# Axial convolution, two ConvLSTM layers and an inverted residual: x rounded ahead of the recurrence's weights, and a zero fill moved behind the hat function

### What is the reference?

```python
# layer 0: taps at fractional distances, linear interpolation between two neighbours
def _shift1d(x, s, axis):
    ...
    return (1 - frac) * gather(0) + frac * gather(1)
m = _axial_dw(x, wh_m, ww_m, r_m)
l = _axial_dw(x, wh_l, ww_l, r_l)
...
# layers 1 and 2: two scans over the rows, one from the top, one from the bottom
def step(carry, xr):
    h, c = carry
    inp = jnp.concatenate([xr, h], axis=1)
    gates = conv1d(inp, w_mid, 'SAME') + b          # width 3, 96 -> 192 channels
    i, f, g, o = jnp.split(gates, 4, axis=1)
    c2 = sigmoid(f) * c + sigmoid(i) * tanh(g)
    h2 = sigmoid(o) * tanh(c2)
    return ((h2, c2), h2)
...
x = _L0_conv_ref(x, ...)   # axial filters, gates by row and column
x = _L1_conv_ref(x, ...)   # recurrence, projection, norm, + x
x = _L2_conv_ref(x, ...)
x = _L3_conv_ref(x, ...)   # inverted residual
```

### What does the change do?

GpSimd's fill of the unused part of `hs` waits for the semaphore that VectorE raises with the finished hat function. In a recurrence, the rounding of the first two x rows stands before the rounding of the weights in VectorE's program; the third row's rounding stays where it was. The wait for the cleared buffers is now there twice, the second time without effect.

```diff
@@ axial_filters, block.gpsimd
                 pool.iota(disti[:, :], [[1, SPAN]], base=-(H - 1), channel_multiplier=0).then_inc(iota_done, 1)
                 pool.wait_ge(iota_done, 1)
 
+                pool.wait_ge(hat_ready, 1)
                 pool.memset(hs[32:64, H // 2:, :], 0.0).then_inc(zeroed, 1)
@@ lstm_scans, block.vector
                 for d in range(2):
                     f = far[d]
                     nc.vector.memset(cell[f:f + C, :], 0.0).then_inc(cells[d], 1)
+                def split_hi(t, r):
+
+                    dve.wait_ge(x_in[r], 16 * t - 16 * r + 32)
+                    if not (isinstance(t, int) and t < 2):
+
+                        for d in range(2):
+                            dve.wait_ge(x_spread[d][r], (t - r) * (SPREAD // 2))
+                            dve.wait_ge(x_lo[d], t - 1)
+                    nc.vector.tensor_copy(inner(x_rows(r, slice(0, K))), wide(xf[0:K, r, :])).then_inc(x_hi, 1)
+
+                dve.wait_ge(cleared, 3)
+                for r in range(2):
+                    split_hi(r, r)
                 dve.wait_ge(w_loaded, 32)
...
-                for r in range(3):
-                    split_hi(r, r % 2)
+                split_hi(2, 0)
                 with dve.Fori(0, H // 2 - 2) as k:
                     step(k)
```

More of the change, by code:

```diff
@@ L815, in _ @@
                         nc.vector.memset(begun[:, 6 * d + i:6 * d + i + 1], 0.0).then_inc(first, 1)
[L817 to L825, removed]
                 def step(k, more=2, last=False):
```

### What does the profiler show before the change?

One profiled execution on the slowest core, in us unless ns is written; L12 is line 12 of the kernel. 1 busy time (PEld: TensorE's weight loads), 2 busy tenths in 40 slices (PEclk: granted clock), 3 DMA queues, 4 the chain that ended last, 5 costly groups with the idle time before them and its releaser, 6 DMA issues. The chain is left out here.

```text
span 2011.8 us, 41164 instructions
## 1 busy us (share of the span) xinstructions
PE 1595.3 (79%) x13002; PEld 940.3 (47%) x13002; DVE 1479.1 (74%) x2699; ACT 1171.4 (58%) x2257; POOL 637.3 (32%) x577
## 2 busy tenths in 40 slices
PE   6979418888888888803888888888860899999997
PEld 5545215555555555302555555555520344444444
DVE  5548858888888888654888888888856766666666
ACT  1115207888888888642888888888853434444341
POOL 2010015555555555302555555555500000000000
PEclk9999659999999999856999999999985799999999
DMA  2759356666666666565666666666576011011100
GB/s 64 251 201 217 93 135 105 107 106 107 107 108 107 107 106 103 97 144 130 106 107 106 108 106 107 106 106 107 85 119 161 15 34 34 21 31 34 34 18 25
DMA packets 132266, 199.40 MB, mean 99 GB/s; under 512 B 28528, under 2 KB 47824, under 8 KB 131920
## 3 DMA queue, kind: packets, MB, share of 16 engines
q1 hardware_dynamic: 132176, 198.08, 52.8%
HBM read 73.72 MB, written 37.75 MB: 55 GB/s over the span
## 5 line engine op out<-in xcount | busy, mean ns | idle before, releaser
L719 PE MATMUL gates_l<-xh_l,w_l 128*112 128x512 f32 x3072 | 801.2, 410 | 124.4 <-ACT xh_l L756 124.2
L719 PEld LDWEIGHTS gates_l<-xh_l,w_l 128*112 128x112 f32 x3072 | 502.8, 176 | 421.9 <-issue 286.5
L683 POOL TENSOR_TENSOR xh_l<-hs,xh_l 48x512 fp32r<-48x512 f32 x252 | 299.9, 1190 | 444.8 <-ACT xh_l L756 444.8
L692 POOL TENSOR_TENSOR xh_l<-xf_l,xs_l 48x512 fp32r<-48x512 f32 x256 | 307.1, 1200 | 47.8 <-DVE xs_l L825 47.4
L719 PE MATMUL gates_l<-xc_l,w_l 128*112 128x512 f32 x512 | 164.9, 403 | 143.0 <-DMA xc_l<-xs_l 135.8
L849 DVE TENSOR_TENSOR hs<-gate_o_l,tanh_c_l 48x256 f32 (+1 forms) x512 | 193.3, 416 | 73.9 <-ACT tanh_c_l L785 70.1
L1289 PE MATMUL b_dw<-b_hid,b_diag 32*32 32x512 f32 x6840 | 235.5, 601 | 0.0
L785 ACT ACTIVATE tanh_c_l<-cell_l 48x256 f32<-48x256 f32 x512 | 158.1, 342 | 99.2 <-DVE cell_l L840 99.2
L775 ACT ACTIVATE gate_if_l<-gates_l 112x512 f32<-112x512 f32 x256 | 151.3, 591 | 105.0 <-PE gates_l L719 101.8
L840 DVE TENSOR_TENSOR cell_l<-keep_l,gates_l 48x512 f32<-48x512 f32 x256 | 178.5, 697 | 26.6
L836 DVE TENSOR_TENSOR gates_l<-gate_if_l,gates_l 48x512 f32<-48x512 f32 x256 | 178.4, 697 | 22.3 <-ACT gates_l L779 1.0
(11 more groups left out here) (150 smaller groups left out, 1457.0 us busy)
## 6 DMA issues: line engine op xcount, KB each, us to landing
xc_l<-xs_l SPq DMA_DIRECT2D x512, 99.0 KB, 3.0
xh_l<-xs_l SPq DMA_DIRECT2D x512, 66.0 KB, 2.4
xf_l<-rows SPq DMA_DIRECT2D x256, 96.0 KB, 2.2
hs<-rows SPq DMA_DIRECT2D x32, 384.0 KB, 9.9
rows<-hs SPq DMA_DIRECT2D x32, 384.0 KB, 5.1
xr<-in_x_rows SPq DMA_DIRECT2D x24, 256.0 KB, 2.7
xc<-in_x_cols SPq DMA_DIRECT2D x24, 256.0 KB, 2.9
mixed<-stage SPq DMA_DIRECT2D x24, 256.0 KB, 3.0
```

Of the source, the lines that this page charges most:

```text
L683: pool.tensor_tensor(inner(xh[n:n + C, d, 1 - s, LO, :]), whole, inner(xh[n:n + C, d, 1 - s, HI, :]).bitcast(F32), ALU.subtract).then_inc( ...
L692: pool.tensor_tensor(inner(xh[f:f + C, d, s, HI, :]), wide(xf[f:f + C, s, :]), inner(x_rows(s, slice(f, f + C))).bitcast(F32), ALU.subtrac ...
L719: return nc.tensor.matmul(ps[d][m][0:K, :], w[:, d, q, m, :], padded(tile)[:, :, lo:lo + W], start=first, stop=last)
```

### How fast was the old version?

| what | value |
|---|---|
| time, median of 3 runs | 2010.66 us (2002.27 to 2011.61) |
| the profiled execution's own time | 2013.56 us |
| its span | 2011.8 us |
| granted TensorE clock, mean of the span | 0.926 |
| TensorE busy | 1595.3 us (79%) |
| VectorE busy | 1479.1 us (74%) |
| ScalarE busy | 1171.4 us (58%) |
| GpSimd busy | 637.3 us (32%) |
| first matmul of the first stage | 16.59 us |
| first matmul of the first recurrence | 288.35 us |
| first matmul of the second recurrence | 933.88 us |

### Did it help?

Run time went down by 1.2%.

The kernel takes 1985.13 us (median of 5 runs, 1981.36 to 1990.09), against 2010.66 us, now also of 5 runs (2002.27 to 2011.61). The two medians lie 25.5 us apart; the ratio, which goes by all runs, is 0.9884 with a 95% interval of 0.9856 to 0.9913, so about 23 us less. That is clearly faster, and by more than the range on record allowed (1988 to 2002 us, 1995.2 as the likeliest). The execution profiled after took 1985.13 us, its span is 1983.2 us.

The account below looks back on a forecast made before the run. The prediction took TensorE's waiting at the start and at the heads of the two recurrences as what the change shortens: 2010.66 - 10.7 - 4.8 = 1995.2 us, with a range of 1988 to 2002 us.

Parts of the forecast that it names:

- The start: Building of the axial filters: GpSimd's zero fill holds VectorE's cast; with the fill behind the hat, TensorE starts 10.7 us earlier.
- VectorE's copies out of PSUM: Axial filters, beside the moved fill: even if all were held, TensorE has eight banks before needing the second back; charged nothing.
- The weights: Head of each recurrence: x spread up to 4.4 us earlier, weights beside GpSimd's subtractions; gain 0.3 to 4.4 us, 2.4 taken.
- The step that failed: Heads of both recurrences: the whole gain was TensorE beginning earlier, 2.4 us each, twice 4.8 us.

### Why was the prediction wrong?

It had the direction right, and the size too small: 15.5 us forecast, about 23 us measured. The start was forecast well; what was missing lies in the two recurrences, whose first rows waited for a transfer that the forecast didn't look at.

**The start: right.** The forecast was that GpSimd's zero fill holds VectorE's cast and that TensorE would start 10.7 us earlier. It starts 10.77 us earlier, at 5.82 instead of 16.59 us, and the cast takes 0.15 us instead of 10.96. With half of the fill left in its old place, the cast ended 0.08 us behind that half. The Trainium skill's page "SBUF — State Buffer", section "Who interferes with whom", says that a cast in a two-port mode and a GpSimd instruction take one port pair as a lock, for a whole instruction; the trace agrees as far as the wait goes (10.96 us for a cast that takes 0.15 alone); in which mode this cast runs, no run here shows. For VectorE's copies out of PSUM beside the fill the forecast charged nothing, and they took 0.66 us as ever.

**The weights: the mechanism right, the gain a little under the likeliest.** With x rounded first, rounding the weights would share time with GpSimd's subtractions; the forecast was that the first matmul would gain 0.3 to 4.4 us per recurrence, 2.4 as the likeliest. It gained 1.4 and 1.5. The masked part of the weights took 6.16 us beside the subtractions instead of 2.46, the four subtractions 7.28 instead of 4.93, and the first matmul is now released by VectorE's last instruction behind the weights instead of by the spread of x.

**The step that failed: that the first matmul's start is the end of a recurrence's head.** The forecast put the whole gain of a recurrence down to TensorE's earlier first matmul (2.4 us, twice 4.8), and stopped reading there. The main cause of the missing time is one wait further on. Before the loop VectorE also rounds the third x row, a look-ahead that only row 2 needs. That row's load is issued only behind the spread of rows 0 and 1, 11.3 us after the first rounding began (293.61 against 282.29 us), and lands some 4.5 us later. So row 0's cell, whose first gate was ready at 293.44 us, waited until 298.62, because VectorE's program has this rounding in front of it. Moving the first rounding up moved this whole chain: row 0's cell begins 5.3 us earlier in the first recurrence (24.76 instead of 30.10 us into the head) and 4.6 us in the second. TensorE's idle gap behind it (4.19 and 3.07 us) went as well, and so did the slow matmuls of row 1: twelve of them took 5.43 and 4.58 us before, 3.09 and 3.11 after, in the first recurrence at a granted clock of 0.50 before and 1.00 after. The recurrences became 6.95 and 5.37 us shorter, 12.3 us where 4.8 were forecast. Two runs show that it was this wait. With the third row's load issued earlier in the old kernel, and the first matmul where it was, the recurrences fell to 547.31 and 546.35 us and the kernel to 0.9958 of its time. With the rounding of x moved alone they fell to 546.70 and 546.29 us, and the kernel again to 0.9958.

**What is left.** One profile of each kernel isn't enough for the last microsecond. The first stage took 144.49 to 146.05 us in the three profiles with the whole fill in its old place and 134.02 to 135.06 in the four with it behind the hat function, 10.8 us apart by the means, which is what TensorE's start gained. The first recurrence took 552.24 to 553.72 us in the three profiles with its old code and 546.70 to 546.77 in the three with x rounded first, 6.1 us apart; the second 551.58 to 551.69 and 546.29 to 546.32, 5.3 us apart. That makes 22.1 us, against 23.3 us by the ratio, and 11.4 of it in the recurrences, where 4.8 were forecast. The profiled pair shows 28.6 us, of which 6.8 lie in the four stages that nothing changed. These four take 747.6 to 761.1 us in eight profiles of seven versions, in no order that follows the edits, and the profile before has the longest; so they are put down to the spread between executions. Timed alone, the two parts made 0.9963 and 0.9958, together 0.9921 where the whole made 0.9884 and 0.9880. The lengths of the changed stages add up to within half a microsecond, so the parts do not help each other there. The parts were timed on another chip than the repeat of the whole, with medians of 2004.41 and 2007.25 us for the kernel before; whether that makes the difference is not shown. In the kernel after, row 0's cell still begins 0.6 and 1.0 us behind its first gate, because the third row's rounding ends last; x rounded first and the third row loaded earlier were not run together.

### What carries over to other kernels?

The head of a pipelined loop does not end with the first matmul: follow it into the first two iterations, and look for the look-ahead instruction that stands in front of iteration 0 in an engine's own order. Its operand's transfer may be queued behind transfers that nobody waits for yet. A short VectorE instruction whose span is many times its work, and which ends together with a long GpSimd instruction, may be waiting, though the profile counts it as busy; moving half of the GpSimd instruction, as here, tells. A fill that nobody waits for yet can then go behind the VectorE work that somebody does wait for. And a stage's length in one profile carries a spread of its own: with the same code the first recurrence differed by 1.5 us here, the residual block by 6.

### What did the runs show of the hardware?

VectorE's own fill of 128x2048 elements took 1.76 us beside GpSimd's fill and 1.76 us without it, while the 64x127 cast behind it was held for the rest of GpSimd's instruction. So it is not every VectorE instruction that the fill holds. The masked weights, which read two operands from SBUF, took 6.16 us beside GpSimd's subtractions and 2.46 us alone; each of the four instructions took 0.9 us longer. The Trainium skill's page "SBUF — State Buffer", section "Who interferes with whom", says that a VectorE instruction with two SBUF inputs contends with a GpSimd instruction that reads SBUF; the trace agrees with it. The subtractions rose from 4.93 to 7.28 us, but for the most part not there: the first of them took 2.96 us instead of 1.19 beside the plain casts of the weights, while these kept their 0.97 us each. So here it was GpSimd that was held, by VectorE.
